# Block 1 scan: the zeros of the score product go into r, one 512-column product per row group, states made before the scan, y centred by its transposition

## The edit

The zeros of the other heads go into r (`rfour`) and no longer into k, so that one product per group of 32 rows, with 512 columns, gives the scores of four heads. Score banks are taken in pairs, three pairs in turn, and VectorE masks 1,024 columns at once. The products of k and v for all tiles are made between the fourth and the fifth tile of the gate's projection, and the states of all chunks are carried on before the scan (`carry`). The transposition of y becomes a product with a matrix that also takes off the mean of each group of 8 channels; ScalarE squares straight from PSUM, VectorE sums the squares, and GpSimd takes the power -0.5. Gamma and beta are multiplied with the gate for all tiles at once on GpSimd. The addition of u to the mask moves ahead of the second residual sum. `rT` and `kwhole` change places in SBUF.

```diff
+        "centre": (p == i) - (p // HN == i // HN) / HN,
...
-        kfour = carve(8 * N, at=sc_at).rearrange("p (f i n) -> p f i n", f=2, i=4)
-        rT = v3(carve(2 * N, at=sc_at + 8 * N), 2, N)
+        rfour = carve(8 * N, at=sc_at).rearrange("p (f t i n) -> p f t i n", f=2, t=NT, i=4)
+        kwhole = v3(carve(2 * N, at=sc_at + 8 * N), 2, N)
         hf = v3(carve(FC * N, at=sc_at + 10 * N), FC, N)
+        ggam = v3(carve(NT * D, at=sc_at + 10 * N), NT, D)
+        gbet = v3(carve(NT * D, at=sc_at + 12 * N), NT, D)
+        states = carve(B * 3 * 2 * P, at=sc_at + 14 * N).rearrange("p (b g f n) -> p b g f n", b=B, g=3, f=2)
...
         vn = v3(carve(NT * D), NT, D)
         gn_at = used[0]
         gn = v3(carve(NT * D), NT, D)
-        kwhole = v3(carve(2 * N, at=gn_at), 2, N)
+        rT = v3(carve(2 * N, at=gn_at), 2, N)
...
-        PS = [ctx.enter_context(nc.psum_tensor(f"ps{i}", [P, 512], F32)) for i in range(8)]
+        PAIR = [ctx.enter_context(nc.psum_tensor(f"ps{i}", [P, 1024], F32)) for i in range(4)]
+        PS = [PAIR[i // 2][:, i % 2 * 512:(i % 2 + 1) * 512] for i in range(8)]
...
                                     pattern=[[0, H1], [1, P]], channel_multiplier=-1).then_inc(s_wmc, 1)
 
             for f in range(2):
-                pool.wait_ge(s_kf, 2 * f + 2)
+                pool.wait_ge(s_rT, 2 * f + 2)
                 if f == 0:
                     pool.wait_ge(s_const, 16)
                 for i in range(4):
-                    nc.gpsimd.tensor_scalar(kfour[:, f, i, :], kwhole[:, f, :], const("fourth")[:, i:i + 1], None,
-                                            ALU.mult).then_inc(s_kfour, 1)
+                    nc.gpsimd.tensor_scalar(rfour[:, f, :, i, :], rT[:, f, :].rearrange("p (t n) -> p t n", n=P),
+                                            const("fourth")[:, i:i + 1], None, ALU.mult).then_inc(s_rfour, 1)
 
             pool.wait_ge(s_mix, 4)
             pool.wait_ge(s_v1, NT)
             nc.gpsimd.memset(vpr, 0.0).then_inc(s_vd, 1)
             pool.wait_ge(s_vd, 1)
 
-            def heads_and(t, k):
-
-                g = gst[:, k, (t % 4) * H1:(t % 4 + 1) * H1]
-                return xn[:, t, 0:D].rearrange("p (h n) -> p h n", n=HN), g.unsqueeze(2).broadcast_to([P, H1, HN])
-
-            def centred(t):
-                y, g = heads_and(t, 1)
-                pool.wait_ge(s_gmean, t + 1)
-                nc.gpsimd.tensor_tensor(y, y, g, ALU.subtract).then_inc(s_gc, 1)
-
-            def gated(t):
-
-                z = xn[:, t, 0:D]
-                y, g = heads_and(t, 1)
-                if t == 0:
+            def gate_scales(k):
+                if k == 0:
                     pool.wait_ge(s_gbh, 1)
                     pool.wait_ge(s_g, NT)
-                pool.wait_ge(s_gr, t + 1)
-                nc.gpsimd.tensor_tensor(y, y, g, ALU.mult).then_inc(s_zs, 1)
-                pool.wait_ge(s_zs, 3 * t + 1)
-                nc.gpsimd.tensor_tensor(z, z, gb[:, 0, :], ALU.mult).then_inc(s_zs, 1)
-                pool.wait_ge(s_zs, 3 * t + 2)
-                nc.gpsimd.tensor_tensor(z, z, gb[:, 1, :], ALU.add).then_inc(s_zs, 1)
-                pool.wait_ge(s_zs, 3 * t + 3)
-                nc.gpsimd.tensor_tensor(z, z, gn[:, t, :], ALU.mult).then_inc(s_z, 1)
+                nc.gpsimd.tensor_tensor((ggam, gbet)[k], gn, gb[:, k, :].unsqueeze(1).broadcast_to([P, NT, D]),
+                                        ALU.mult).then_inc(s_gg, 1)
+
+            def gated(t):
+
+                z = xn[:, t, 0:D]
+                y = z.rearrange("p (h n) -> p h n", n=HN)
+                g = gst[:, 0, (t % 4) * H1:(t % 4 + 1) * H1]
+                r = gst[:, 1, (t % 4) * H1:(t % 4 + 1) * H1]
+                pool.wait_ge(s_gv, t + 1)
+                nc.gpsimd.tensor_scalar(r, g, 1.0 / HN, GN_EPS, ALU.mult, ALU.add).then_inc(s_gs, 1)
+                pool.wait_ge(s_gs, 2 * t + 1)
+                nc.gpsimd.tensor_tensor(r, r, rsm[:, 2, 0:1].broadcast_to([P, H1]), ALU.pow).then_inc(s_gs, 1)
+                pool.wait_ge(s_gs, 2 * t + 2)
+                nc.gpsimd.tensor_tensor(y, y, r.unsqueeze(2).broadcast_to([P, H1, HN]), ALU.mult).then_inc(s_zs, 1)
+                pool.wait_ge(s_zs, 2 * t + 1)
+                nc.gpsimd.tensor_tensor(z, z, ggam[:, t, :], ALU.mult).then_inc(s_zs, 1)
+                pool.wait_ge(s_zs, 2 * t + 2)
+                nc.gpsimd.tensor_tensor(z, z, gbet[:, t, :], ALU.add).then_inc(s_z, 1)
 
             for t in range(NT):
                 if t >= 2:
                     pool.wait_ge(s_yTp, 2 * (t - 1))
                 dst = vpr[:, t % 2, :, :].rearrange("p g (a c) -> p g a c", a=4)[:, :, :, 0:HN]
                 nc.gpsimd.tensor_copy(dst, vn[:, t, :].rearrange("p (g a c) -> p g a c", g=8, a=4)).then_inc(s_vd, 1)
-                if t >= 2:
-                    centred(t - 2)
-                if t >= 3:
-                    gated(t - 3)
-            centred(NT - 2)
-            gated(NT - 3)
-            centred(NT - 1)
+                if t < 2:
...
@@ -814,32 +809,27 @@
                 act.wait_ge(s_gp, t + 1)
                 if t == 0:
                     act.wait_ge(s_knp, NT)
-                    act.wait_ge(s_kfour, 8)
+                    act.wait_ge(s_rfour, 8)
+                    act.wait_ge(s_rw, 4)
                 nc.scalar.activation(gn[:, t, :], PS[t % 4][:, 0:D], ACT.Tanh, scale=0.5).then_inc(s_gt, 1)
-            def group_std(t):
-                act.wait_ge(s_gv, t + 1)
-                g = [gst[:, k, (t % 4) * H1:(t % 4 + 1) * H1] for k in range(2)]
-                nc.scalar.activation(g[1], g[0], ACT.Sqrt).then_inc(s_gs, 1)
-
-            def group_squares(t):
-                act.wait_ge(s_gc, t + 1)
-                nc.scalar.activation(gnt[:, (t % 4) * D:(t % 4 + 1) * D], xn[:, t, 0:D], ACT.Square).then_inc(s_gq, 1)
+            def y_rows(t):
+                act.wait_ge(s_ynp, t + 1)
+                if t >= 4:
+                    act.wait_ge(s_gv, t - 3)
+                nc.scalar.activation(xn[:, t, 0:D], PS[6][:, 2 * P:4 * P], ACT.Copy)
+                nc.scalar.activation(gnt[:, (t % 4) * D:(t % 4 + 1) * D], PS[6][:, 2 * P:4 * P], ACT.Square)\
+                  .then_inc(s_yn, 1)
 
             for t in range(NT):
                 for f in range(2):
-                    u = 2 * t + f
-                    act.wait_ge(s_yTp, u + 1)
+                    act.wait_ge(s_yTp, 2 * t + f + 1)
+                    if t >= 2 and f == 0:
+                        act.wait_ge(s_ynp, t - 1)
+                    nc.scalar.activation(yTs[:, t % 2, f, :], PS[6 + f][:, 0:P], ACT.Copy).then_inc(s_yT, 1)
                     if t >= 1 and f == 0:
-                        act.wait_ge(s_ynp, t)
-                    nc.scalar.activation(yTs[:, f, 0:P], PS[4 + u % 2][:, 0:P], ACT.Copy).then_inc(s_yT, 1)
-                    if t >= 1:
-                        (group_squares, group_std)[f](t - 1)
-                act.wait_ge(s_ynp, t + 1)
-                nc.scalar.activation(xn[:, t, 0:D], PS[7][:, 0:D], ACT.Copy).then_inc(s_yn, 1)
-            group_squares(NT - 1)
-            for t in range(NT):
-                if t == 2:
-                    group_std(NT - 1)
+                        y_rows(t - 1)
+            y_rows(NT - 1)
+            for t in range(NT):
                 act.wait_ge(s_zTp, t + 1)
                 nc.scalar.activation(xnT[:, :, t * P:(t + 1) * P], PS[t % 2][:, 0:D].rearrange("p (c n) -> p c n", c=DC),
                                      ACT.Copy).then_inc(s_zT, 1)
...
@@ -1200,111 +1190,75 @@
                 dve.wait_ge(s_ffd, t + 1)
                 nc.vector.tensor_tensor(xs[:, t, :], PS[t % 4][:, 0:D], xs[:, t, :], ALU.add).then_inc(s_x2, 1)
 
-            dve.wait_ge(s_gb, 32)
-
-            nc.vector.tensor_scalar(gb[:, :, :], gb[:, :, :], 0.5, None, ALU.mult).then_inc(s_gbh, 1)
-            for t in range(NT):
-                x2_add(t)
-            settle()
-            mixture(3)
-            for t in range(NT):
-                dve.wait_ge(s_knp, t + 1)
-                if t == 0:
-                    dve.wait_ge(s_kdec, 1)
-
-                nc.vector.tensor_tensor(kn[:, t, :].rearrange("p (h c) -> p h c", c=HN),
-                                        PS[4 + t % 4][:, 0:D].rearrange("p (h c) -> p h c", c=HN),
-                                        kdec.unsqueeze(2).broadcast_to([P, H1, HN]), ALU.mult).then_inc(s_kn, 1)
             dve.wait_ge(s_wmc, 1)
             for h in range(H1):
                 note(nc.vector.scalar_tensor_tensor(wmask[:, h, :], ident, urow[:, h:h + 1], wmask[:, h, :],
                                                     ALU.mult, ALU.add))
             settle()
-            for t in range(NT):
+            dve.wait_ge(s_gb, 32)
+
+            nc.vector.tensor_scalar(gb[:, :, :], gb[:, :, :], 0.5, None, ALU.mult).then_inc(s_gbh, 1)
+            for t in range(NT):
+                x2_add(t)
+            settle()
+            mixture(3)
+            for t in range(NT):
```

(205 more changed lines are left out.)

## The program it belongs to

```python
def _L1_attn_ref(x, time_maa_k, ..., time_decay, time_faaaa, Wr, Wk, Wv, Wg, Wo, gamma, beta):
    ...
    r = (xr @ Wr.T).reshape(B, T, Hh, Nn).transpose(0, 2, 1, 3)
    k = (xk @ Wk.T).reshape(B, T, Hh, Nn).transpose(0, 2, 3, 1)
    v = (xv @ Wv.T).reshape(B, T, Hh, Nn).transpose(0, 2, 1, 3)
    g = jax.nn.silu(xg @ Wg.T)
    ...
    def step(state, inp):
        rc, kc, vc = inp
        att = rc @ kc * w_mat
        yc = att @ vc + rc @ state * wb
        new_state = ws * state + kc * wk @ vc
        return (new_state, yc)
    state0 = jnp.zeros((B, Hh, Nn, Nn), x.dtype)
    _, ys = jax.lax.scan(step, state0, (rr, kk, vv))
    y = ys.transpose(1, 0, 3, 2, 4).reshape(B, T, Hh, Nn)
    mu = jnp.mean(y, axis=-1, keepdims=True)
    var = jnp.mean(jnp.square(y - mu), axis=-1, keepdims=True)
    yn = ((y - mu) / jnp.sqrt(var + EPS)).reshape(B, T, C) * gamma + beta
    out = yn * g @ Wo.T
    return out
```

## Where the time went without the edit

| quantity | value |
|---|---|
| median of 3 runs | 656.07 us (654.11 to 657.35) |
| the profiled execution's own time | 636.54 us |
| its span | 634.8 us |
| busy in the span: PE / DVE / ACT / POOL | 462.2 / 340.3 / 189.2 / 368.1 us |
| mean granted TensorE clock | 0.882 |

### One profiled run, no edit

One profiled execution on the slowest core, in us unless ns is written; L12 is line 12 of the kernel. 1 busy time (PEld: TensorE's weight loads), 2 busy tenths in 40 slices (PEclk: granted clock), 3 DMA queues, 4 the chain that ended last, 5 costly groups with the idle time before them and its releaser, 6 DMA issues.

```text
span 634.8 us, 9240 instructions
## 1 busy us (share of the span) xinstructions
PE 462.2 (73%) x2672; PEld 302.1 (48%) x2672; DVE 340.3 (54%) x927; ACT 189.2 (30%) x504; POOL 368.1 (58%) x334
## 2 busy tenths in 40 slices
PE   3920930666867786888877777887948998998986
PEld 1710310224544453554444444555833477787875
DVE  4899424823434443344344434443266546788984
ACT  1332100123424343343334323343116511221122
POOL 5067772375777777777777878754101792104444
PEclk9985966656889889899879989988979999999898
DMA  8502504513778777778778778784440000000001
GB/s 312 204 1 59 133 5 98 151 19 104 174 195 198 184 189 181 199 193 195 184 175 195 202 176 217 178 201 93 90 169 0 2 0 1 1 2 3 2 3 66
DMA packets 49010, 75.48 MB, mean 119 GB/s; under 512 B 13576, under 2 KB 30312, under 8 KB 48808
## 3 DMA queue, kind: packets, MB, share of 16 engines
q1 hardware_dynamic: 31992, 53.77, 27.9%
q0 software_dynamic: 16992, 21.38, 18.5%
HBM read 58.34 MB, written 15.99 MB: 117 GB/s over the span
## 4 chain that ended last, share of the span: by engine, by line
PE 27%; POOL 25%; issue 18%; DVE 11%; DMA 8%; another core or an unknown queue 6%; ACT 5%; SPq 0%; POOLq 0%; DVEq 0%; ACTq 0%
PE ps L1316 19%; POOL big L543 8%; POOL routed L557 8%; POOL big L550 7%; DMA routed<-big 4%; DMA big<-tok_tab,big 3%; DVE big L1294 3%; PE ps L1584 2%; PE ps L1321 2%; DVE big L919 1%; PE ps L1603 1%; DMA big<-in_maa 1%; DVE big L916 1%; DVE big L923 1%
## 5 line engine op out<-in xcount | busy, mean ns | idle before, releaser
L1316 PE MATMUL ps<-big 128*128 128x352 f32 (+4 forms) x768 | 232.7, 452 | 25.8 <-issue 20.6
L1316 PEld LDWEIGHTS ps<-big 128*128 128x128 f32 (+2 forms) x768 | 151.3, 206 | 88.0 <-issue 56.6
L543 POOL DMA_INDIRECT big<-val_tab,big x128 | 124.5, 973 | 62.5 <-issue 38.1
L557 POOL DMA_INDIRECT routed<-big x64 | 103.7, 1621 | 54.4 <-ACT big L724 34.5
L550 POOL DMA_INDIRECT big<-tok_tab,big x64 | 63.5, 992 | 39.7 <-DVE big L992 20.5
L1032 DVE COPY big<-ps 88x256 f32<-88x256 f32 x64 | 26.9, 420 | 102.6 <-PE ps L1408 44.9
L1316 PE MATMUL ps<-xnT,big 128*128 128x512 f32 (+1 forms) x104 | 54.6, 682 | 30.0 <-ACT big L701 16.6
L1321 PE MATMUL ps<-cst,big 128*128 128x128 f32 x144 | 31.0, 305 | 51.8 <-DMA big<-tok_tab,big 40.9
L1024 DVE SCALAR_TENSOR_TENSOR big<-big,ps 128x176 f32<-128x176 f32 x64 | 21.6, 338 | 76.6 <-ACT big L719 41.1
L714 ACT ACTIVATE big<-ps 128x256 f32<-128x256 f32 x64 | 24.6, 384 | 110.4 <-PE ps L1321 71.9
L1321 PEld LDWEIGHTS ps<-cst,big 128*128 128x128 f32 x144 | 18.4, 151 | 69.1 <-DMA big<-tok_tab,big 47.6
(11 more groups left out here) (179 smaller groups left out, 623.5 us busy)
## 6 DMA issues: line engine op xcount, KB each, us to landing
big<-in_w SPq DMA_DIRECT2D x64, 352.0 KB
big<-in_w SPq DMA_DIRECT2D x64, 176.0 KB
big<-q_dram SPq DMA_DIRECT2D x144, 32.0 KB
routed<-big POOLq DMA_DIRECT2D x2, 1152.0 KB
big<-val_tab,big POOLq DMA_INDIRECT x128
big<-routed SPq DMA_DIRECT2D x4, 512.0 KB, 4.5
q_dram<-big SPq DMA_DIRECT2D x24, 64.0 KB
tok_tab<-xn SPq DMA_DIRECT2D x1, 1280.0 KB
```

What stands on the lines that cost most here:

```text
L543: nc.gpsimd.indirect_dma_start(vals[:, group, side, c, :], None, val_tab, bass.IndirectOffsetOnAxis(ap=vidxT[:, col:col + 1], axis=0))\
L557: nc.gpsimd.indirect_dma_start(routed[e % 2], bass.IndirectOffsetOnAxis(ap=sidx[:, e:e + 1], axis=0), ye[:, e % 2, :], None, compute_op=AL ...
L1316: last = nc.tensor.matmul(o, w, m, start=(n == 0), stop=(n == len(pairs) - 1))
```

## On the chip

Slower: a run takes 2.7% more time than it did.

The changed kernel is slower. Its time is 1.027 of the kernel before (95% interval 1.021 to 1.034) over the undisturbed runs, which are those within 1.5% of a kernel's fastest: three of the ten before, at 633.1 to 639.8 us, and all ten after. The medians over all ten runs of each differ less, 653.78 us (650.0 to 658.9) against 649.83 us (633.1 to 659.9), so what each stage gained or lost is read from the traces.

A forecast was written before the change was run, and what follows sets the result against it. The prediction took TensorE to bound the scan after the change; scan -15, work ahead of it +7 and the end -3 us summed to -11 us, so 645 us, range 634 to 660.

The forecast's parts named there:

- a scan 15 us shorter: The scan, 67.3 us before, was to take 52 us for 16 units at 3.2 to 3.4 us each.
- a stretch ahead of it 7 us longer: Ahead of the scan, the moved products, masks and state carrying with a short stall were to cost 7 us in all.
- an end 3 us sooner: Behind the scan, the first output product, 5.2 us after the last outputs before, was to begin about 3 us sooner.
- the sum: The forecast's total over scan, stretch ahead and end: -15 + 7 - 3 = -11 us, so 645 us.
- Behind the scan the norm has fewer hand-overs: Reason given for the end: the first output product can begin about 3 us sooner.
- being the bound: In the scan after the change, TensorE was to set the time at 3.2 to 3.4 us a unit, VectorE needing some 2.6.
- the scores: In the scan, 512-column score products were to cost TensorE 1.7 us a unit if row groups overlap as before.
- the strongest way to slower: Four long score products not overlapping: 3.4 us a unit, scan 80 us, end 672 us; slower by over 0.5% given 0.15.
- the products of k and v: Ahead of the scan, twelve such products were to cost 3 us.
- their masks: Ahead of the scan, the masks of the products of k and v were to cost 2 us.
- carrying the states: Ahead of the scan, eight carrying steps of 0.44 us were to delay the last gates by 3.5 us.
- a short stall: Ahead of the scan, a wait where the mask's u goes ahead of the residual sum, within the 7 us, not sized separately.

## Afterwards

### Why the prediction was wrong

The forecast was 645 us and faster, from a scan 15 us shorter, a stretch ahead of it 7 us longer and an end 3 us sooner. The kernel became 2.7% slower. That the measured median of 653.8 us still lies between the stated 634 and 660 us is luck: the forecast took its gain from 656.1 us, the median of three runs, where ten runs gave 649.8 us.

**The main cause is one operation on GpSimd that the sum did not hold.** The change puts the inverse root of the group variances there as a power -0.5, which takes 5.43 us a tile of 128 x 32 values. With its neighbours it makes a round of 8.5 us a tile on GpSimd, longer than the 5.7 us that a tile's two units of the scan take when nothing on GpSimd holds them (45.3 us for 16 units). With the power made a multiplication of the same operands, which leaves the root out, and nothing else changed, it took 0.24 us, and the scan and the stage behind it lost 11.9 + 15.2 = 27.1 us.

**The step that failed** is the sentence "Behind the scan the norm has fewer hand-overs", with TensorE named as "being the bound" of the scan. It counted hand-overs and not the time of the operation that replaced them, so the power stood in the sum at nothing, and it left GpSimd out of the list of engines. The runs showed 5.43 us a tile in its place, and GpSimd as the bound of the scan and of the end. The trace before had a price, in a small place: the power of block 0's layer norm (minimum, median and maximum ns, first and last start, form).

```profile
L528 POOL TENSOR_TENSOR rstd<-rstd,rsm x4: 1002/1047/1149, 8.3 to 477.2; 128x4 f32<-128x4 f32 x4
```

That is 1.05 us for 4 values a partition. The new operation has 32, and (5.43 - 1.05) / 28 = 0.16 us a value: between these two sizes the time grows with the count. Eight times as many values at the old time, 8 x 1.05 = 8.4 us, would have been an estimate on the high side, and already a part of it was more than the sum allowed for. A page of the Trainium skill, "GPSIMD Engine Reference" (Engine selection), puts GpSimd at about 2 times VectorE's time for elementwise operations of two inputs. The multiplication of 128 x 32 at 0.24 us, beside VectorE's 0.18 us for such a product in the trace before, is within that. The page does not name the power, and no run here has VectorE's time for one; at 5.43 us on GpSimd it is 23 times the multiplication.

**What was right.** The scan by itself gained more than forecast. Freed of the power it takes 45.3 us where it took 67.3 us: 22 us, against 15 in the sum, and 2.8 us a unit, against 3.2 to 3.4. TensorE, busy for 44.4 of the 45.3 us, is then the bound, as forecast; the term that was mis-sized is the scores. The forecast took overlap of two row groups, as between the alternating products before, hence 1.7 us a unit. The four products of 512 columns took 1.15 us (the 8 records of a unit), though a record of 512 columns on all 128 rows takes 13.99 / 32 = 0.44 us, and eight of them in a row would take 3.5 us. By this ratio about three of the four row groups run at once, so the strongest way to slower that the forecast named, no overlap between the four long products, did not come. The Trainium skill, "TensorEngine Tiling (Array Packing)" (Key Properties), says that tiles operate independently, and the trace agrees (1.15 us, not 3.5). Behind the scan, freed of the power, the end takes 12.5 us against 17.7: 5 us sooner, against 3.

**The stretch ahead was mis-sized.** It was put at 7 us and measured 13.8 us. The parts named for it, 3 us for the products of k and v, 2 us for their masks and 3.5 us for carrying the states, add up to 8.5 us and not to 7, and that is without the stall. With the additions of u put back, the stretch is still 57.9 - 51.1 = 6.8 us longer than before, so those parts took less than they were priced at. The other 7.0 us are the additions themselves, priced as "a short stall". VectorE takes 11.6 us for them at their new place and took 8.5 us at the old one, the residual sums stand behind them in its queue, and TensorE waits 5.5 us for the first of those. After the wait it works at a lower granted clock, a mean of 0.79 over the next 10.7 us, between its two levels of 1.2 and 2.4 GHz, where the whole stretch had 1.00 before. The lines of the additions before and after, TensorE's wait with its releaser in brackets, then the 10.7 us behind the wait (the stretch, its length, busy time and count of PE, PEld, DVE, ACT and POOL, the granted clock, the DMA share, GB/s):

```profile
535.65 8.49 DVE L1220 SCALAR_TENSOR_TENSOR big<-cst,big 128x128 f32<-128x128 f32 x32
...
520.58 11.60 DVE L1195 SCALAR_TENSOR_TENSOR big<-cst,big 128x128 f32<-128x128 f32 x32
...
533.47 11.14 PE L1270 MATMUL ps<-big 128*128 128x256 f32 x40 [5.55 <-DVE xs L1191]
...
533.50:544.20 10.70, 10.70 (x39) 9.03 (x40) 2.09 (x6) 0.00 (x0) 7.84 (x3) 0.79 0.00 0
```

**The account.** In the traces: 13.8 us ahead, -10.1 us in the scan, +10.0 us behind it, 13.7 us in all. Without the power the last two are -22.0 and -5.2 us. With the additions put back as well, and a square root on ScalarE with a reciprocal on VectorE for the power, the whole computation took 617.36 us, 0.969 of the kernel before (0.959 to 0.978).

**Left open.** The ratio's 2.7% is some 17 us, and the stages show 13.7 us; the two traces differ by 20.1 us, since the first of the three stages begins 6.4 us later in the changed kernel. It begins as late (504.6 us) with the power made a multiplication, and as early as before (497.0 to 498.9 us) in the three traces with the additions put back. By the medians the additions put back gave 9.7 us with the power and 13.0 us with the multiplication, by the stages 7.0 and 7.8 us. Whether their place also costs something in the code ahead of the stages, or whether this is the spread of the runs, is not shown. The runs of the kernel before differ by up to 27 us, and no trace tells why. Why VectorE's additions are slower at the new place was not tried; GpSimd works on r at the same time there and did not at the old place, which is a lead and no more.

### What to carry to other kernels

When a change moves a step to an idle engine, price that step in its new form on that engine before counting hand-overs, and look for the same operation anywhere in the trace, however small: its time and its number of values gave the warning here. Then make the list of engines again for the stage after the change, the idle one included, because the queue that was never the bound can become it, and what stands behind the slow step in that queue (here the copy of v) stops the rest. An independent block of work is not free at a gap in time; it has to stand behind, in its own engine's queue, the step that another engine waits for.

### What was not expected of the hardware

- A power on GpSimd took 1.05 us for 128 x 4 values and 5.43 us for 128 x 32; a multiplication of the same operands took 0.24 us.
- Four float32 products of 32 rows and 512 columns, issued one row group after the other, took 1.15 us, not the 3.5 us that eight records of 128 rows in a row would take.
- After TensorE's waits of 5.7 us and more for the last tiles of z, the last 8 records of the output products took 3.62 us; in the run with the multiplication the last 8 took about half as long, 1.89 us, with a granted clock of 1.00 over the stage in place of 0.68.
